# Block attention of the Post stream: scores ahead of the values, two tiles in flight, division moved onto the weighted values

**Trace summary.** The page is one execution under the profiler, slowest core; times in us unless marked ns, Lnnn a source line. Parts: engine busy times, 40 slices in busy tenths (PEclk is TensorE's granted clock), DMA queues, the critical chain, the costliest instruction groups (busy, mean ns, idle before and its releaser), DMA issues.

```text
span 3059.8 us, 53699 instructions; the slowest of 8 cores (3019.0 to 3059.8 us)
## 1 busy us (share of the span) xinstructions
PE 2025.8 (66%) x18464; PEld 1398.7 (46%) x18464; DVE 2152.4 (70%) x1811; ACT 1722.9 (56%) x2942; POOL 463.0 (15%) x870
## 2 busy tenths in 40 slices
PE   4326535445444868967969858879838689667858
PEld 3212213223223644644745635656624556446747
DVE  3468767468777878889976988787999778940120
ACT  2446744556445758667758658568647467630222
POOL 1121101112110211110112101211101111001211
PEclk8556767667675989988989979989958889778979
DMA  7786749689893988865877857877726757525646
GB/s 147 170 219 172 191 122 218 139 219 239 198 255 87 272 237 229 236 195 155 254 238 238 229 151 210 252 225 233 208 69 182 224 156 210 158 84 187 210 149 200
DMA packets 330396, 593.98 MB, mean 194 GB/s; under 512 B 57082, under 2 KB 200890, under 8 KB 330130
## 3 DMA queue, kind: packets, MB, share of 16 engines
q0 software_dynamic: 104096, 361.42, 41.0%
q1 hardware_dynamic: 226036, 229.13, 28.6%
HBM read 420.18 MB, written 70.42 MB: 160 GB/s over the span
## 4 chain that ended last, share of the span: by engine, by line
PE 36%; DMA 20%; ACT 14%; issue 11%; DVE 9%; SPq 9%; POOL 0%; DVEq 0%; ACTq 0%; POOLq 0%
PE PB L1586 16%; PE PB L1634 8%; ACT dA L1277 6%; DMA xh<-hist 3%; DMA XS<-d_xs 3%; DVE U L927 3%; PE PB L1671 3%; DMA d_win<-fw 2%; PE FB L1455 2%; SPq L475 2%; SPq L541 2%; DMA hT<-d_yg 2%; ACT L1277 2%; DVE U L943 2%; SPq L458 1%
## 5 line engine op out<-in xcount | busy, mean ns | idle before, releaser
L927 DVE TENSOR_TENSOR_SCAN U<-dA,U 128x3088 bf16<-128x3088 f32 (+1 forms) x192 | 1128.1, 5876 | 170.2 <-ACT dA L1277 170.0
L1277 ACT ACTIVATE dA<-DXR,cst_sb 128x384 f32<-128x384 f32 (+1 forms) x1536 | 742.3, 567 | 193.0 <-DVE U L927 111.1
L1586 PE MATMUL PB<-wp_sb,hT 128*128 128x256 bf16 x5120 | 608.4, 278 | 48.4 <-DMA hT<-d_yg 34.2
L1634 PE MATMUL PB<-xnP,wp_sb 128*128 128x384 bf16 (+1 forms) x3072 | 541.2, 325 | 70.7 <-ACT hT L1367 69.2
L1586 PEld LDWEIGHTS PB<-wp_sb,hT 128*128 128x128 bf16 x5120 | 509.6, 100 | 127.2 <-issue 57.4
L1634 PEld LDWEIGHTS PB<-xnP,wp_sb 128*128 128x128 bf16 x3072 | 311.5, 103 | 248.7 <-issue 112.5
L739 POOL DMA_DIRECT2D wp_sb<-d_wp x392 | 207.2, 529 | 1425.7 <-PE PB L1634 857.1
L911 DVE TENSOR_TENSOR U<-DXR,bcB_sb 128x3072 bf16<-128x3072 bf16 (+1 forms) x192 | 301.8, 1576 | 105.3 <-DMA DXR<-DX 93.9
L943 DVE TENSOR_TENSOR U<-U,bcC_sb 128x3072 bf16<-128x3072 bf16 (+1 forms) x192 | 302.4, 1575 | 0.1
L1455 PE MATMUL FB<-fxn,fw 128*128 128x384 bf16 (+1 forms) x1280 | 256.9, 353 | 58.0 <-ACT xs L1231 38.2
L1082 DVE TENSOR_TENSOR XR<-XR,PB 128x512 f32<-128x512 f32 x96 | 64.7, 681 | 320.6 <-PE PB L1591 320.6
(11 more groups left out here) (153 smaller groups left out, 2191.4 us busy)
## 6 DMA issues: line engine op xcount, KB each, us to landing
wp_sb<-d_wp POOLq DMA_DIRECT2D x392, 512.0 KB, 5.3
DXR<-DX SPq DMA_DIRECT2D x256, 288.0 KB, 5.9
fw<-d_win POOLq DMA_DIRECT2D x160, 256.0 KB, 5.1
wp_sb<-d_qv POOLq DMA_DIRECT2D x60, 512.0 KB, 6.0
x<-xh SPq DMA_DIRECT2D x256, 99.0 KB, 4.3
DXR<-DX SPq DMA_DIRECT2D x128, 192.0 KB, 4.3
wp_sb<-wp POOLq DMA_DIRECT2D x40, 512.0 KB, 14.0
d_wp<-wp_sb POOLq DMA_DIRECT2D x40, 512.0 KB, 12.4
```

What stands on the lines that cost most here:

```text
L927: ve.tensor_tensor_scan(out=u, data0=dA[:, p % 2, 0:8 * (T + 2)], data1=u, initial=0.0, op0=ALU.mult, op1=ALU.add).then_inc(*at("scan", p))
L1277: a = ac.activation(out=seg(dA, p % 2, T)[:, 4 * h + j, 2:T + 2], in_=DXR[:, p % 3, h, 0:T], func=AF.Exp, scale=Aq[:, col:col + 1])
L1586: m = te.matmul(out=PB[:, b, q2 * 256:(q2 + 1) * 256], lhsT=lhs(pc * 8 + kk, j), rhs=w[:, kk * 256:(kk + 1) * 256], start=(pc == 0 and kk ...
L1634: m = te.matmul(out=PB[:, b + i, 0:T], lhsT=w[:, i * 1024 + c * 128:i * 1024 + (c + 1) * 128], rhs=xnP[:, c, 0:T], start=(c == 0), stop=False)
```

**Timings so far.**

- median of 3 runs: 3060.19 us (3045.65 to 3184.95)
- the profiled execution: 3061.31 us, span 3059.8 us on core 6
- spans of the cores: 3019.0 to 3059.8 us
- busy: TensorE / VectorE / ScalarE / GpSimd: 2025.8 / 2152.4 / 1722.9 / 463.0 us
- chain that ended last, by engine: PE 36%, DMA 20%, ACT 14%, issue 11%, DVE 9%, SPq 9%
- granted clock of TensorE, mean of core 6: 0.812

**Computes.**

```python
x = x + mamba_block(layernorm(x))            # D=1024, ED=2048, 16 states
x = x + ffn(layernorm(x))                    # 1024 -> 4096 -> 1024, GELU, plus a low-rank term
# block attention, 16 heads of 64, blocks of 64 tokens
q, k, v = layernorm(x) @ Wq + bq, layernorm(x) @ Wk + bk, layernorm(x) @ Wv + bv
attn = softmax(einsum("bnihd,bnjhd->bnhij", q, k) / 8)
x = x + einsum("bnhij,bnjhd->bnihd", attn, v)
x = x + ffn(layernorm(x))
```

**Patch.** The scores of the first tile are issued ahead of the projection of the values, and the other tiles' steps are interleaved so that two tiles are under way. The unnormalized exponentials are transposed; the multiplication by the reciprocal sum is done in PSUM on the weighted values, ahead of the addition. The exponentials alternate between two places in `hT`. The second norm factor (minus mean times reciprocal deviation) is made by ScalarE, one small instruction a tile, where it was one of VectorE. The low-rank product of each FFN (`low`) goes behind the first piece of the second projection. The planner's offsets are other numbers.

```diff
@@ plan_order: LEAD, MARGIN, WINDOW and RELOAD have other numbers, such as @@
-    WINDOW = {"SP": 0.0, "POOL": 4.604, "DVE": 22.532, "ACT": 2.061, "PE": 0.0}
-    RELOAD = 2.917
+    WINDOW = {"SP": 0.149, "POOL": 0.099, "DVE": 0.491, "ACT": 2.82, "PE": 0.197}
+    RELOAD = 0.124
@@ banks of the attention @@
+                b0, b1 = pbank[(k, "q", 6)], pbank[(k, "q", 7)]
+                take((k, "sc", 0), 2, ("pc", k, 0), b0)
                 for h in range(2):
                     for j in range(nt):
-                        take((k, "v", h, j), 1, ("ve", k, h, j))
-                for j in range(nt):
-                    take((k, "sc", j), 2, ("pc", k, j))
-                    take((k, "pv", j), 2, ("ra", k, "t", 0, j))
+                        take((k, "v", h, j), 1, ("ve", k, h, j), b1 + (h * nt + j) % 2)
+                take((k, "sc", 1), 2, ("pc", k, 1), b1)
+                take((k, "pv", 0), 2, ("ra", k, "t", 0, 0), b0)
+                take((k, "pv", 1), 2, ("ra", k, "t", 0, 1), b1)
...
@@ vector_P, moments: the second factor @@
+                ve.tensor_scalar(out=psn[:, 1, 0:nt], in0=pmv[:, 0:nt, 0:1].rearrange("p j o -> p (j o)"), scalar1=-1.0, scalar2=None,
+                                 op0=ALU.mult)
...
-                ve.wait_ge(*sv("pr", k, st))
-                ve.scalar_tensor_tensor(out=psn[:, 1, 0:nt], in0=pmv[:, 0:nt, 0:1].rearrange("p j o -> p (j o)"), scalar=-1.0,
-                                        in1=psn[:, 0, 0:nt], op0=ALU.mult, op1=ALU.mult).then_inc(*at("prs", k, st))
@@ vector_P, attention @@
-                    ve.tensor_mul(out=p16, in0=nmx[:, 2, :].rearrange("p (a o) -> p a o", o=1).to_broadcast((128, 16, 64)),
-                                  in1=p16).then_inc(*at("pnm", k, j))
...
+                def weighted(j):
+                    b = pb(k, "pv", j)
+                    o = PB[:, b:b + 2, :].rearrange("p b t -> p (b t)")
+                    ve.wait_ge(*sv("av", k, j))
+                    ve.wait_ge(*sv("rc", k, j))
+                    ve.tensor_mul(out=o.rearrange("p (c e t) -> p c e t", c=8, e=2), in0=o.rearrange("p (c e t) -> p c e t", c=8, e=2),
+                                  in1=nmx[:, 2, :].rearrange("p (e c o) -> p c e o", e=2, o=1).to_broadcast((128, 8, 2, 64))).then_inc(*at("pnm", k, j))
+                    yield k, 1.2
+                    ve.wait_ge(*sv("pnm", k, j))
+                    ve.tensor_add(out=XR[:, j, :], in0=XR[:, j, :], in1=o).then_inc(*at("ra", k, "t", 0, j))
+                    yield k, 1.2
+
+                yield from scores(0)
+                yield from sums(0)
+                yield from scores(1)
+                yield from weighted(0)
+                yield from sums(1)
+                if nt == 3:
+                    yield from scores(2)
...
@@ scalar_P @@
+                ac.wait_ge(*sv("pr", k, st_src[st]))
+                for j in range(nt):
+                    a = ac.activation(out=psn[:, 1, j:j + 1], in_=psn[:, 1, j:j + 1], func=AF.Identity, scale=psn[:, 0, j:j + 1])
+                a.then_inc(*at("prs", k, st_src[st]))
...
+                    if (h, j) == (1, 0):
+                        yield from exp_scores(0)
+            yield from turned(0)
+            for j in range(1, nt):
+                yield from exp_scores(j)
+                yield from turned(j)
@@ tensor_P, second projection of the FFN: low() is the product with lv @@
+                                    if ready and n == pidx[(k, pkind, npc - 1)] and j == 0:
+                                        te.wait_ge(*sv(*ready))
...
+                            if second and m_ == 0:
+                                yield from second()
...
-                te.wait_ge(*sv("vs", k, st))
...
+                                  "2" + st, ("2" + st,), lambda h, j: ("om", k, st, h, j), low, ("vs", k, st))
@@ tensor_P, attention @@
-                te.wait_ge(*sv("pnm", k, j))
...
+            def turn(j):
+                te.wait_ge(*sv("ex", k, j))
...
+            te.wait_ge(*sv("qe", k, 7))
+            yield from scores(0)
+            yield from values(0)
+            yield from values(1)
+            yield from scores(1)
+            yield from turn(0)
+            yield from weigh(0)
+            yield from turn(1)
+            if nt == 3:
+                yield from scores(2)
+            yield from weigh(1)
+            if nt == 3:
+                yield from turn(2)
+                yield from weigh(2)
```

More of the change, by code:

```diff
@@ L91, in plan_order @@
         "SP": {
-            "F": (1.502, 2.964, 10.943, -0.79, 17.791, -14.581),
-            "S": (-132.263, -142.72, -125.884, -124.738, -115.12, -121.48),
-            "P": (18.987, 11.974, 10.371, -12.369, 25.493, 16.576),
+            "F": (60.464, 54.38, 72.42, 59.245, 78.464, 34.276),
+            "S": (-170.012, -182.462, -160.622, -158.815, -145.926, -147.757),
+            "P": (59.859, 53.641, 45.346, 16.662, 76.796, 51.16),
         },
         "POOL": {
-            "F": (-29.082, -39.282, -29.993, -34.854, -49.586, -50.703),
-            "P": (-36.605, -29.241, -26.356, -33.517, -41.166, -32.954),
+            "F": (-59.409, -74.843, -59.852, -60.138, -79.337, -79.983),
+            "P": (-106.981, -98.201, -92.384, -91.762, -96.187, -92.123),
         },
         "DVE": {
-            "F": (-15.671, -11.708, 5.057, -1.661, 3.869, 10.046),
-            "S": (34.764, 50.485, 30.923, 35.837, 52.115, 47.655),
-            "P": (-6.361, 1.115, 5.173, -3.293, -4.236, -12.028),
+            "F": (32.243, 30.655, 53.118, 39.134, 61.239, 42.143),
+            "S": (63.285, 85.599, 67.222, 72.526, 84.04, 89.438),
+            "P": (19.924, 28.934, 36.098, 20.972, 28.98, 11.487),
         },
         "ACT": {
-            "F": (13.473, 9.652, 27.638, 5.323, 21.919, 9.873),
-            "S": (132.342, 121.402, 130.68, 118.019, 138.052, 128.109),
-            "P": (-29.344, -37.488, -26.275, -32.883, -23.368, -26.099),
+            "F": (-11.631, -15.585, -2.092, -32.026, 9.554, -13.735),
+            "S": (170.046, 158.275, 174.953, 157.738, 186.439, 175.607),
+            "P": (-33.501, -37.69, -31.42, -34.806, -33.443, -28.206),
         },
         "PE": {
-            "F": (-49.999, -60.175, -14.611, -53.9, -43.236, -47.405),
-            "S": (-103.329, -108.319, -120.169, -122.997, -90.919, -109.45),
-            "P": (-69.088, -79.178, -84.18, -87.664, -79.943, -76.803),
+            "F": (-70.163, -80.125, -25.699, -74.919, -61.837, -76.36),
+            "S": (-93.071, -110.083, -120.66, -129.018, -109.262, -126.995),
+            "P": (-86.957, -93.354, -100.919, -101.311, -91.637, -88.38),
         },
@@ L116, in plan_order @@
     MARGIN = {
[L117 to L121, removed]
-    }
-    WINDOW = {"SP": 0.0, "POOL": 4.604, "DVE": 22.532, "ACT": 2.061, "PE": 0.0}
-    RELOAD = 2.917
+        "SP": {"F": 0.051, "S": 0.075, "P": 0.622},
+        "POOL": {"F": 0.0, "P": 2.539},
+        "DVE": {"F": 0.021, "S": 0.0, "P": 0.0},
+        "ACT": {"F": 0.041, "S": 0.368, "P": 0.0},
+        "PE": {"F": 0.0, "S": 0.015, "P": 0.0},
+    }
+    WINDOW = {"SP": 0.149, "POOL": 0.099, "DVE": 0.491, "ACT": 2.82, "PE": 0.197}
+    RELOAD = 0.124
     pos = {}
@@ L1022, in build_program, with take @@
     nxt = 0
-    def take(key, n, release):
+    def take(key, n, release, b=None):
         nonlocal nxt
-        if n == 2 and nxt % 2:
-            nxt = (nxt + 1) % 4
-        b = nxt
+        if b is None:
+            if n == 2 and nxt % 2:
+                nxt = (nxt + 1) % 4
+            b = nxt
         pbank[key] = b
@@ L1049, in build_program @@
                     take((k, "q", m), 2, ("qe", k, m))
+                b0, b1 = pbank[(k, "q", 6)], pbank[(k, "q", 7)]
+                take((k, "sc", 0), 2, ("pc", k, 0), b0)
                 for h in range(2):
                     for j in range(nt):
-                        take((k, "v", h, j), 1, ("ve", k, h, j))
-                for j in range(nt):
-                    take((k, "sc", j), 2, ("pc", k, j))
-                    take((k, "pv", j), 2, ("ra", k, "t", 0, j))
+                        take((k, "v", h, j), 1, ("ve", k, h, j), b1 + (h * nt + j) % 2)
[3 more added lines that the diff above has]
+                if nt == 3:
+                    take((k, "sc", 2), 2, ("pc", k, 2), b0)
+                    take((k, "pv", 2), 2, ("ra", k, "t", 0, 2), b0)
             else:
@@ L1059, in build_program @@
                     take((k, "h" + st, m), 2, ("ga", k, st, m))
-                take((k, "w" + st), 1, ("vs", k, st))
                 for h in range(2):
@@ L1063, in build_program, with p16 @@
                         take((k, "2" + st, h, j), 1, ("ra", k, st, h, j))
+                    if h == 0:
+                        take((k, "w" + st), 1, ("vs", k, st))
     def pb(*key):
         return pbank[key]
+    def p16(T, j):
+        return 24 * T + 2048 * (j % 2)
     def vector_P(ve):
@@ L1090, in moments @@
                 ve.wait_ge(*sv("pag", k, st))
```

(109 more changed lines are left out.)

**Effect.** Faster: a run takes 4.1% less time than it did.

The changed kernel takes 2927.86 us (median of 4 runs, 2916.49 to 3019.31) against 3052.92 us for the kernel before: ratio 0.9594, 95% interval 0.9524 to 0.9664, about 125 us faster. The forecast was 3012 us, with a range down to 2955. The medians leave out nothing, while the ratio, as those of the experiments, leaves out executions in which one die runs at a lower clock.

A forecast was written before the change was run, and what follows sets the result against it. The prediction took VectorE's scan to set the pace up to about 2700 us, then Post as a single chain on TensorE. Savings of 12, 18 and 7 us (37) plus a guessed 10 gave 3012 us, range 2955 to 3062.

The forecast's parts named there:

- the scan is what the next Post waits for, so a faster attention in the early chunks mostly makes Post wait longer: Up to about 2700 us: VectorE, busy 93.82 of 100 us, sets the pace, so early attention savings mostly become waiting.
- about 10 us, called a guess: New order and gaps closed earlier, with PE at 56% in an attention stretch: about 10 us, without a row.
- a sum of 37 us: End path, attention of chunks 4 and 5 plus low-rank product in three FFNs: 37 us less waiting.
- 12 for chunk 5's attention: Chunk 5: tile 0's softmax under the values' projection and two tiles in flight save about one 11.7 us tile period, 12 us.
- 18 for chunk 4's: Chunk 4's attention, three tiles in 42.9 us with scan steps between: one and a half periods saved, 18 us.
- 7 for the low-rank product in three FFNs: Three FFNs on the end path: low-rank product behind the first piece hides two waits, 2.2 us each, 7 us.
- nothing of size goes away: Whole change: no sizeable work removed; the reciprocal multiplication moves to the weighted values at the same 1024 elements, only waiting goes.
- The slow side: VectorE: offsets put Post ahead of scan, chunk 5's scan ends 70 to 100 us later, about 3125 us; over 2% slower 0.05.
- The fast side: VectorE before 2700 us: the same offsets close its gaps, time under 2980 us; faster by over 2% 0.36.

**Why the prediction was wrong.**

**The main cause.** The kernel became 4.1% faster because the third stream, Post, is one chain of work from about 1060 us to the end, and each chunk's block attention stood in it with TensorE and ScalarE waiting for VectorE. The waits for the softmax's VectorE instructions fell from 140.9 to 18.9 us over the kernel (the transposes then waited 20.7 us for the exponentials of ScalarE instead), and the attention of the six chunks became shorter by 26, 33, 24, 24, 21 and 12 us on one and the same core. With the old attention put back (offsets of the order fitted anew) the ratio to the kernel before was 0.988 instead of 0.959; with the new attention in the last two chunks only, 0.994.

**The step that failed: "the scan is what the next Post waits for, so a faster attention in the early chunks mostly makes Post wait longer".** It was read from a busy share: VectorE at 93.82 of 100 us in one stretch before 2700 us. That stretch lay in an attention, where VectorE carried Post and scan at once. What should have been read is whether Post ever waited for its scan. It did not: on core 4 Post of chunks 1 to 5 started 70, 62, 40, 36 and 102 us after its scan's end, held by the Post ahead of it, and on all eight cores Post's load of the scan's output was issued 21 to 99 us after the last store of that output had landed. The direct test came from the new offsets put on the old code. The last scan ended 93 us earlier, and the kernel took 3098.3 us, 1.6% more, since its Post was slower up to chunk 4. The prediction gave about 10 us, called a guess, to all that lay ahead of chunk 4; the start of chunk 4's Post moved by 72 us on core 4 and by 86 us in the median of the cores.

**The steps that held, and a sum that fits in part by luck.** The forecast for the end of the kernel was a sum of 37 us: 12 for chunk 5's attention, 18 for chunk 4's, 7 for the low-rank product in three FFNs. (The median before, 3060.2, less 37 and 10 makes 3013, a rounding away from the 3012 given.) From the start of chunk 4's Post to the end core 4 took 38 us less (621 to 583). The two attentions are right: chunk 5's gave 12 us (49 to 37), chunk 4's 21 (82 to 61). Of the low-rank product, the two FFNs of chunk 5 show about what was forecast, 2.2 us each: the stretch from the evacuation of its first low-rank product to the next norm went from 69.0 to 66.1 us, and the last, up to the end, from 67.1 to 64.8. The third, chunk 4's FFN behind the attention, became longer, 106.6 to 110.4 us up to the start of the next Post. Counted from chunk 4's attention on, where the forecast put its 37 us, the gain is 29 us; the other 9 came from chunk 4's Post ahead of its attention, which the forecast left to the scan. That nothing of size goes away held too: VectorE's busy time is 2149.9 us after 2152.4.

**The ways out it named.** The slow side, the offsets putting Post ahead of the scan so that the scan ends later, did not happen: the last scan ended 65 us earlier on core 4. The fast side, below 2980 us, did, but not by the mechanism that was named, the offsets closing VectorE's gaps: the new offsets alone made the old code slower.

**The parts.** With norm offsets by ScalarE and the low-rank product in place throughout, overlapping the tiles and putting the scores ahead of the values is worth 1.7 to 1.8 points of the ratio, and the division behind the weighted values 1.1 to 1.2. These sizes are rough: with the new attention in the last two chunks the kernel should have been some 17 us faster than with the old one everywhere (its last two chunks took 589 us on core 4 against 606), and it measured 0.6 points slower, so the order fitted to each kernel may move it by about a point. The old attention with the other two edits measured 0.988. How those 1.2 points split between norm offsets, low-rank product and refitted order was not tried.

**What stays open.** The attention is 140 us shorter in sum on core 4 and the end 110 us earlier. Part of the difference is seen: in the changed kernel Post's second load of the scan's output for chunk 4 is issued at 2327.1 us, as the last store lands (2327.0), 5.5 us behind the first load. There the scan is the limit, for some 5 us. Another part is longer stretches around the attention. Chunk 3's attention is 24 us shorter, but from the start of its Post to the next it takes 421 us instead of 429; chunk 4's norm and FFN behind the attention take 124 us instead of 116. A likely reason is that Post moved forward by more than the scan did, so that more of it shares the engines with the scan: the last scan ends 14 us into that stretch of chunk 4 before, and 51 us into it in the changed kernel. No run isolates this. With the attention alone changed the gain was 73 us, and what the other edits and the order have in the remaining 52 us is not told apart.

**Beside the Trainium skill.** "Perfetto Trace Analysis" of the Trainium skill, section Identifying the Most-Contended Engine, advises to optimize first the engine with the highest occupancy. Here that is VectorE (70%), and the gain did not come from less work on it: its busy time did not change, and the kernel became 4.1% faster. The section Optimization Strategy of that page asks to find what blocks the gaps of the engine concerned. Asked of TensorE in the attention, that question points at the cause: the transposes waited 95.7 us for VectorE before. "TensorE: Matmul & The Clock Gate" of the Trainium skill, section on the array's architectural detail, says that ScalarE and VectorE take their queue strictly in order. The trace fits that but does not test it: in the changed kernel the exponentials of tile 0 of chunk 2 are ready at 1718.22 us, and their sum starts at 1719.18 us, when a scan of 6.58 us that was started at 1712.68 is over (timeline of VectorE):

```profile
1712.68 6.58 DVE L927 TENSOR_TENSOR_SCAN U<-dA,U 128x3088 bf16<-128x3088 f32 x1
1719.18 1.20 DVE L1147 TENSOR_REDUCE nmx<-hT 128x16 f32<-128x1024 bf16 x1
```

**What to carry to other kernels.**

Where several streams share the engines, ask of each stream's start what it waited for: its input, or its own predecessor. A stream that starts tens of microseconds after its input is ready, because the piece of the same stream ahead of it was not done, is the limit there, whatever the busiest engine is, and the waits inside it count. In such a chain move instructions of a shared, busy engine off the way between two others (here the division, behind the product that it scales), and run a second tile in the waits that remain. And expect the gain to shrink once the chain has caught up with its input.

**What the hardware showed that was not expected.**

The granted clock of TensorE rose where the waits went. It was 0.72 on average in chunk 3's attention before and 0.92 after, and over the whole kernel 0.813 and 0.829 (median of the cores). In the last chunk of the kernel before, both groups of 32 transposes of 64x64 follow a wait for VectorE (6.96 and 7.69 us), stand in rows with a granted clock of 0.50, the level of 1.2 GHz, and take 1.06 us. In the changed kernel the first group follows the scores directly, at a granted clock of 1.00 (2.4 GHz), and takes 0.70 us; the second, after a pause of 1.17 us, is at 0.50 again and takes 1.06. One row of the kernel before (core 6), then two of the changed one (core 4); the granted clock is the third number from the end:

```profile
2974.80:2976.00 1.20, 1.06 (x32) 0.96 (x32) 0.00 (x0) 0.00 (x0) 0.00 (x0) 0.50 0.00 0
...
2827.00:2827.80 0.80, 0.71 (x59) 0.60 (x44) 0.71 (x2) 0.00 (x0) 0.00 (x0) 1.00 0.93 287
2831.10:2832.30 1.20, 1.06 (x32) 0.96 (x32) 1.10 (x2) 0.00 (x0) 0.00 (x0) 0.50 0.00 0
```

Over the whole kernel this does not show as less busy time: TensorE was busy for 2025.8 us at a mean of 0.812 in the kernel before, 2041.0 us at 0.827 in the changed one and 2093.2 us at 0.80 with the new offsets on the old code, each on the slowest core. What the higher clock gave back is thus not read from these sums.
